# Head scores of the float32 half on 64 rows, with three banks, and later second maxima

## The chip, the cores and the metric

The kernel runs on the 8 cores of one Trainium2 chip. Each batch row (two of them) belongs to four cores; each core computes everything it needs for 256 of the row's 1024 tokens, and the cores don't talk to each other. The metric is the device time of the slowest core: a median of 299.88 us over three runs (299.80 to 299.98).

## The reference, cut to what matters

Two layers over x of 2 x 1024 x 128. Layer 0 is a gated attention with one head plus two feed-forward nets. Layer 1 has two attentions side by side: one computed in bfloat16 on rows mixed by a small convolution, the other in float32, followed by a router and eight experts:

```python
q = split_heads(x @ Wq); k = split_heads(x @ Wk); v = split_heads(x @ Wv)   # 16 heads of 8
scores = jnp.einsum('bhqd,bhkd->bhqk', q, k) / jnp.sqrt(jnp.float32(HD))
ctx = jnp.einsum('bhqk,bhkd->bhqd', jax.nn.softmax(scores, axis=-1), v)
out1 = _layernorm(x + ctx @ Wo + bo, ln1_g, ln1_b)
# top-2 of 8 experts on out1, gelu(out1 @ We1) @ We2, weighted; _layernorm(out1 + acc)
```

All that this document speaks of is in layer 1's attention over heads (the head stage) and what stands beside it: the two attentions with 16 heads of 8 columns each, and the start of the router.

## The kernel before, in words

The five engines run programs written by hand; semaphores order them. The head stage treats the 16 heads of the float32 attention first (half a = 0, groups 0 to 3 of four heads), then those of the bfloat16 one (a = 1, groups 4 to 7). Each group has eight steps, one per tile of 128 keys: step t of 0 to 63 is group t // 8, key tile t % 8. Steps 0 to 31 are called the float32 half here, steps 32 to 63 the bfloat16 half.

**Operands.** Two heads share one slot of 128 rows: the even head (parity 0) has rows 0 to 63, the odd one rows 64 to 127. In the float32 half a number is split into three bfloat16 parts; the six products of parts that count are 6 x 8 = 48 rows of contraction, and three more rows carry the negated maximum of each query (against rows of ones in the keys). The queries of a head are kept with zeros in the other head's 64 rows, so that before the change a score matmul contracts all 128 rows.

**Maxima.** Softmax needs the maximum over all 1024 keys of each query first. `peak_scores` (L1163) multiplies 128 queries of one head with all keys, two matmuls of 512 columns into two PSUM banks; `find_peak` on VectorE (L676) reduces the 1024 columns. Each group has eight such maxima (four heads, two query tiles), n = 8g to 8g + 7, so there are 64. When the eight are there, GpSimd splits them into three bfloat16 parts (`split`, L1726 to L1730), TensorE turns them (`turn_maxima`, L1170), VectorE copies the result (`keep_turned`, L683) and SyncE writes it by DMA into the three rows of the query slots (L1842). This is called the turn of the group. The group's first score matmul waits for that DMA (`m_loaded`).

Maxima and turns go through a ring of two double banks (banks 0 and 1, 2 and 3) in a fixed order on both engines: the item at place i may start on TensorE when VectorE has finished item i - 2. `ring_plan` writes the order: eleven maxima ahead of step 0, then one in each step, and two in the steps of `TWO_PEAKS`, until all 64 are given. A group's turn stands three steps after its last maximum, at the latest four steps before its first step.

**One step.** In step t TensorE gives the scores of step t + 1 and the sums of step t, in this order: even scores (`key_scores`, L1185), a maximum, odd scores, a second maximum or a turn where the plan has one, the sums (L1198: four heads, each 32 columns of weights, value rows and a denominator at once; float32 in the first half, bfloat16 in the second). ScalarE takes the exponential of each parity's 128 x 512 scores from PSUM (L1598). The scores of number n = 2t + parity use banks 4 and 5 alternately, and banks 4, 5, 3 in turn from number `THREE_BANKS` on, when the ring has ended; each waits until the exponential that last read its bank is done.

**Beside the steps.** VectorE divides the first half's heads after step 36 (`heads_out`), takes the norm of out1 in steps 45 (`expert_norm`) and 47 (`expert_normed`, which needs a root from GpSimd), copies out1 turned at 49 (`keep_out1`, L714) and routes in steps 51 to 58. TensorE gathers at 36 (bank 6), projects at 39, turns out1 at 49, routes at 51 (L1225) and starts the first expert's matmuls at 52 (L1260, `UP_AT`), which needs the ring's banks 0 to 3 and so waits for the ring's end.

**SyncE's queue.** For each group in order it waits for the group's turn, writes the three rows, and then, after group 0, 1, 2 and 3, has other work before it looks at the next group: after group 1 the store and first part of the bfloat16 attention's operands, after group 2 the second part and 2 MB of expert weights (L1752), after group 3 the rest.

## Time and profile before

| what | value |
|---|---|
| median of three runs | 299.88 us |
| profiled execution, its own time | 299.73 us |
| its span (first to last instruction of the slowest core) | 297.9 us |
| spans of the eight cores | 296.9 to 297.9 us |
| TensorE, VectorE, ScalarE, GpSimd busy | 94%, 64%, 64%, 19% of the span |
| granted TensorE clock | 1.0 in every slice |
| head stage, start of the first and of the last score matmul | 167.6 and 263.2 us |
| score matmuls L1185 | 256, 275 ns mean |
| maxima on VectorE L676 | 64, 1220 ns mean |
| exponentials L1598 | 128, 600 ns mean |

A mean of one instruction holds its latency; matmuls follow each other faster than that, so the pace of TensorE is read from start to start. "Idle before" names what ended an engine's wait.

### The profile page before, as it was taken

To read this page: it belongs to the slowest core of one execution; us is meant where nothing else is said; L and a number is where in the kernel's file an instruction comes from. 1 tells how busy PE (TensorE), PEld (TensorE's weight loads), DVE (VectorE), ACT (ScalarE), POOL (GpSimd) and SP (SyncE) were. 2 spreads that over 40 slices of the span, in tenths; PEclk is the share of its full clock that TensorE was granted. 3 is DMA by queue.
4 is the path that set the end of the run, shared out by engine and by line. 5 is a ranking of instruction groups with operands and counts; after the bars stand their busy time and mean duration, and the time that the engine had idled before them with its cause. 6 is when DMAs were issued, how large, how long until landed. Compare 5 with 4: busy or idle time off the path is not lost.

```text
span 297.9 us, 4703 instructions; the slowest of 8 cores (296.9 to 297.9 us)
## 1 busy us (share of the span) xinstructions
PE 280.4 (94%) x1720; PEld 159.4 (53%) x1720; DVE 192.0 (64%) x360; ACT 190.7 (64%) x353; POOL 57.7 (19%) x96
## 2 busy tenths in 40 slices
PE   8999999989999999999799899999999899989993
PEld 3455554537545556787455434343344444459993
DVE  2967994989705401336997798887889983514215
ACT  2379876676626447426486367777779699984442
POOL 0093060030003603116001847110110120000000
PEclk9999999999999999999999999999999999999999
DMA  5994201000000000000126661047100000000000
GB/s 135 308 316 51 103 0 53 0 0 2 0 0 21 34 0 0 3 0 0 31 78 116 118 211 51 9 81 221 17 0 4 3 0 3 0 0 2 0 3 18
DMA packets 13495, 14.85 MB, mean 50 GB/s; under 512 B 5400, under 2 KB 10016, under 8 KB 13088
## 3 DMA queue, kind: packets, MB, share of 16 engines
q1 hardware_dynamic: 13472, 14.55, 18.8%
q8 instruction: 14, 0.23, 0.3%
q14 instruction: 9, 0.07, 0.1%
HBM read 13.06 MB, written 1.44 MB: 49 GB/s over the span
## 4 chain that ended last, share of the span: by engine, by line
PE 66%; DVE 18%; ACT 9%; issue 3%; DMA 1%; POOL 1%; DVEq 0%; ACTq 0%; POOLq 0%
PE ps L845 12%; PE ps L1163 8%; PE ps L1185 6%; DVE neg_m L676 6%; ACT qk L1598 6%; PE ps L1198 6%; PE ps L1260 5%; PE ps L836 5%; PE ps L1318 4%; PE ps L850 4%; PE ps L1012 3%; PE ps L990 3%; PE ps L942 1%; PE ps L1002 1%; DMA big<-in_L_attn_x 1%
## 5 line engine op out<-in xcount | busy, mean ns | idle before, releaser
L1598 ACT ACTIVATE qk<-ps 128x512 f32<-128x512 f32 (+1 forms) x128 | 73.5, 600 | 21.5 <-PE ps L1185 20.7
L676 DVE TENSOR_REDUCE neg_m<-ps 128x1 f32<-128x1024 f32 x64 | 75.8, 1220 | 10.4 <-PE ps L1163 10.1
L845 PE MATMUL ps<-we,wf 128*128 128x512 f32 x128 | 57.1, 594 | 0.0
L845 PEld LDWEIGHTS ps<-we,wf 128*128 128x128 f32 x128 | 23.5, 190 | 25.3 <-issue 24.9
L1344 ACT ACT_TABLE_LOAD x23 | 29.5, 1283 | 1.1 <-PEq L1935 0.7
L1185 PE MATMUL ps<-qslot,kslot 128*128 128x256 bf16 x128 | 24.4, 275 | 0.4 <-DMA qslot<-m_t 0.4
L1185 PE MATMUL ps<-qk,kslot 128*128 128x256 bf16 x128 | 23.0, 275 | 0.4
L1185 PEld LDWEIGHTS ps<-qslot,kslot 128*128 128x128 bf16 x128 | 10.0, 97 | 20.6 <-ACT qk L1598 9.9
L1198 PE MATMUL ps<-qk,wf 128*32 128x256 f32 x256 | 20.5, 390 | 0.0
L1634 ACT ACTIVATE qk<-ps,cols 128x256 f32<-128x256 f32 x32 | 12.8, 474 | 11.8 <-PE ps L1260 11.7
L1163 PE MATMUL ps<-kslot,qk 128*128 128x512 bf16 x64 | 19.1, 380 | 1.2 <-DVE neg_m L676 1.1
L1163 PE MATMUL ps<-kslot,qslot 128*128 128x512 bf16 x64 | 18.9, 380 | 0.8 <-DVE neg_m L676 0.7
L836 PE MATMUL ps<-big,wf 128*128 128x512 f32 x32 | 15.3, 604 | 2.7 <-issue 2.0
L799 DVE SCALAR_TENSOR_TENSOR stage<-ps,gates,stage 128x128 f32<-128x128 f32 x14 | 4.3, 346 | 19.0 <-PE ps L1318 19.0
L1726 POOL CAST m_split<-neg_m 128x8 bf16<-128x8 f32 x8 | 1.5, 189 | 77.4 <-DVE neg_m L676 77.4
L1260 PE MATMUL ps<-stage_t,we 128*128 128x256 f32 x64 | 16.4, 389 | 0.0
L593 DVE TENSOR_REDUCE nm<-ps 128x1 f32<-128x128 f32 (+7 forms) x8 | 6.1, 758 | 15.8 <-PE ps L992 15.7
L1318 PEld LDWEIGHTS ps<-we,qk 128*128 128x128 f32 x128 | 15.3, 192 | 0.3
L1318 PE MATMUL ps<-we,qk 128*128 128x128 f32 x128 | 15.4, 275 | 0.0
L1185 PEld LDWEIGHTS ps<-qk,kslot 128*128 128x128 bf16 x128 | 9.7, 98 | 10.5 <-ACT qk L1598 5.1
L1260 PEld LDWEIGHTS ps<-stage_t,we 128*128 128x128 f32 x64 | 11.2, 190 | 2.0 <-issue 0.4
L1198 PE MATMUL ps<-qk,big 128*32 128x256 bf16 x128 | 9.4, 283 | 1.9 <-ACT qk L1598 0.7
(241 smaller groups left out, 446.7 us busy)
## 6 DMA issues: line engine op xcount, KB each, us to landing
we<-in_L_ffn_We SPq DMA_DIRECT2D x2, 1024.0 KB, 7.7
wf<-in_wf SPq DMA_DIRECT2D x1, 1280.0 KB, 16.8
rot<-in_rot SPq DMA_DIRECT2D x1, 1024.0 KB, 12.0
wf<-in_wf SPq DMA_DIRECT2D x1, 1024.0 KB, 14.8
w<-in_w SPq DMA_DIRECT2D x1, 960.0 KB, 9.6
kp_dram<-big SPq DMA_DIRECT2D x12, 64.0 KB
kslot<-kp_dram SPq DMA_DIRECT2D x2, 384.0 KB, 6.0
w<-in_w SPq DMA_DIRECT2D x1, 580.0 KB, 14.3
```

Source lines behind the costliest of these rows:

```text
L676: v.tensor_reduce(neg_m[:, g % 2, at:at + 1], pair, AX.X, ALU.max, negate=True).then_inc(S["ring_free"], 1)
L836: ins = mm(ps[:, b, :], wf[:, WF[w] + fc * P:WF[w] + (fc + 1) * P], xn_t[:, blk(n)], start=True, stop=True)
L845: ins = mm(ps[:, bank, :], wf[:, at:at + P], src[:, blk(fc)], start=fc == 0, stop=fc == FC - 1)
L850: ins = mm(ps[:, bank, tile(j)], src[:, fc * BLK + j * P:fc * BLK + (j + 1) * P], weights[:, fc * D:(fc + 1) * D], start=fc == 0, stop=fc ...
L1163: ins = mm(ps[:, bank + f, :], qslot[a][:, own_slot(h), tile(qt)], kslot[a][:, h // 2, blk(f)], start=True, stop=True)
L1185: ins = mm(ps[:, score_bank(n), pair * OWN:(pair + 1) * OWN], kslot[a][:, h // 2, tile(s)], qslot[a][:, own_slot(h), :], start=True, stop= ...
L1198: ins = mm(ps[VW * i:VW * (i + 1), 7, 0:OWN], va[a][:, s, GH * (g % GROUPS) + i, :], probs_of(a, step, (i % 2) * 2 * OWN + (i // 2) * OWN, ...
L1260: ins = mm(ps[:, 2 * (e % 2) + half, m * OWN:(m + 1) * OWN], we1[:, at:at + P], o1_t, start=True, stop=True)
L1318: ins = mm(ps[:, bank, tile(j)], qk[:, e % 2, fc * OWN + j * P:fc * OWN + (j + 1) * P], we2[:, at:at + D], start=fc == 0, stop=fc == FC - 1)
L1344: nc.scalar.add_instruction(mybir.InstLoadActFuncSet(name=nc.get_next_instruction_name(), act_func_set_id=TABLES[name], ins=[], outs=[]))
L1598: fn(probs_of(a, step, par * 2 * OWN, 2 * OWN), ps[:, score_bank(n), :], ACT.Exp, scale=HEAD_SCALE[a]).then_inc(S["probs_done"], 1)
L1634: fn(qk[:, e % 2, fc * OWN:(fc + 1) * OWN], ps[:, 2 * (e % 2) + fc // 2, (fc % 2) * OWN:(fc % 2 + 1) * OWN], ACT.Gelu, bias=col("be1", e * ...
```

## The change

In the float32 half the two parities of a step are given together by a new function, `half_scores`: each matmul contracts only the 64 rows of its own head, even and odd alternate, and the two parities go to two different banks. Three banks (4, 5, 6) serve the scores up to number 65 (step 32), then two as before, and again three (4, 5, 3) from number 108 (step 54) instead of 98 (step 49). The table `SCORES_BEFORE` says how many exponentials each score waits for. Because bank 6 is used by the queries' convolution before and by the gathering at step 36 after, two waits are added. `TWO_PEAKS` keeps three of its eight steps: the last maximum falls to step 49 instead of 44, and the turns of the groups 2 to 7 to steps 12, 20, 28, 36, 44, 52 instead of 11, 18, 25, 31, 39, 47. On GpSimd the root for out1's norm now stands ahead of group 7's split.

```diff
--- before.py
+++ after.py
@@ -47,7 +47,8 @@
 N_PRODUCTS = 6
 MROW = N_PRODUCTS * HD
 VW = 32
-THREE_BANKS = 2 * 49
+THREE_BANKS = 2 * 54
+FREE_SIX = 2 * 33
 UP_AT = (52, 54, 57, 60)
 EPS0, EPS1 = 1e-5, 1e-6
@@ -64,7 +65,7 @@
 AHEAD = 11
 FILLS = (1, 1, 0, 1, 1, 0, 1, 2, 0, 0, 0, 0)
 CONV_AT = {2: ("keys", 1), 5: ("values", 0), 7: ("values", 1), 9: ("queries", 0)}
-TWO_PEAKS = (0, 1, 3, 7, 12, 17, 22, 27)
+TWO_PEAKS = (0, 1, 3)
 TURN_AFTER, TURN_BEFORE = 3, 4
 HEAD_SCALE = (1.0 / math.sqrt(HD), 1.0 / 2.828125)
@@ -75,6 +76,20 @@
+def score_banks():
+    banks, before, last = [], [], {}
+    for n in range(2 * KT * ALL_G):
+        bank = ((4, 5, 6)[n % 3] if n < FREE_SIX else 4 + n % 2 if n < THREE_BANKS else (4, 5, 3)[(n - THREE_BANKS + 2) % 3])
+        banks.append(bank)
+        before.append(last.get(bank, -1) + 1)
+        last[bank] = n
+    return banks, before
+SCORE_BANKS, SCORES_BEFORE = score_banks()
 def parts(kind, n, first=0, end=FC):
@@ -368,7 +383,7 @@
         def score_bank(n):
-            return 4 + n % 2 if n < THREE_BANKS else (4, 5, 3)[(n - THREE_BANKS + 2) % 3]
+            return SCORE_BANKS[n]
         def slot_bank(i):
@@ -1176,8 +1191,10 @@
                 a, n = g // GROUPS, 2 * (KT * g + s) + par
                 if s == par == 0:
                     pe.wait_ge(m_loaded[g % 2], 32 * (g // 2 + 1))
-                if n >= 2:
-                    pe.wait_ge(S["probs_done"], n - 1 if n < THREE_BANKS else n - 2)
+                if SCORES_BEFORE[n]:
+                    pe.wait_ge(S["probs_done"], SCORES_BEFORE[n])
+                if n == 2:
+                    pe.wait_ge(S["bq_kept"], 1)
                 if n == THREE_BANKS:
                     pe.wait_ge(S["ring_free"], ring.n)
                 for pair in range(GH // 2):
@@ -1185,6 +1202,25 @@
                     ins = mm(ps[:, score_bank(n), pair * OWN:(pair + 1) * OWN], kslot[a][:, h // 2, tile(s)],
                              qslot[a][:, own_slot(h), :], start=True, stop=True)
                 ins.then_inc(S["scores_ready"], 1)
+            def half_scores(g, s):
+                n = 2 * (KT * g + s)
+                if s == 0:
+                    pe.wait_ge(m_loaded[g % 2], 32 * (g // 2 + 1))
+                if n == 2:
+                    pe.wait_ge(S["bq_kept"], 1)
+                for par in range(2):
+                    if SCORES_BEFORE[n + par]:
+                        pe.wait_ge(S["probs_done"], SCORES_BEFORE[n + par])
+                for pair in range(GH // 2):
+                    for par in range(2):
+                        h = GH * g + 2 * pair + par
+                        half = slice(64 * par, 64 * (par + 1))
+                        ins = mm(ps[:, score_bank(n + par), pair * OWN:(pair + 1) * OWN], kslot[0][half, h // 2, tile(s)],
+                                 qslot[0][half, own_slot(h), :], start=True, stop=True)
+                        if pair == GH // 2 - 1:
+                            ins.then_inc(S["scores_ready"], 1)
             def sums(g, s):
@@ -1202,6 +1238,8 @@
             def gather(a):
                 pe.wait_ge(S["o_kept"], GROUPS * (a + 1))
+                if a == 0:
+                    pe.wait_ge(S["probs_done"], FREE_SIX)
                 pe.wait_ge(S["acc_ready" if a else "xb_ready"], 1)
                 for m, sel in enumerate(("sel_o", "sel_den")):
                     for g in range(GROUPS):
@@ -1283,8 +1321,7 @@
                         conv_queries()
             pe.wait_ge(S["lv_kept"], 2)
             pe.wait_ge(S["slots_kept"], len(SLOTS))
-            for par in range(2):
-                key_scores(0, 0, par)
+            half_scores(0, 0)
             for g in range(ALL_G):
                 for s in range(KT):
                     t = KT * g + s
@@ -1292,11 +1329,13 @@
                     first = 2 if t == 0 else 0
                     for item in RING_STEPS[t][:first]:
                         ring_work(*item)
-                    if ahead[0] < ALL_G:
+                    if ahead[0] < GROUPS:
+                        half_scores(*ahead)
+                    elif ahead[0] < ALL_G:
                         key_scores(*ahead, 0)
                     for item in RING_STEPS[t][first:first + 1]:
                         ring_work(*item)
-                    if ahead[0] < ALL_G:
+                    if GROUPS <= ahead[0] < ALL_G:
                         key_scores(*ahead, 1)
                     for item in RING_STEPS[t][first + 1:]:
                         ring_work(*item)
@@ -1731,6 +1770,8 @@
                 pool.wait_ge(S["m_split_ready"], n + 1)
             for n in range(ALL_G):
+                if n == ALL_G - 1:
+                    inverse_root(0, "o_var", 1, EPS1, "o_rs", OT)
                 split(n)
                 if n == 0:
                     pool.wait_ge(S["l_n"], 1 + BT)
@@ -1741,10 +1782,6 @@
                     clear_queries()
                     pool.wait_ge(S["m2_kept"], 1 + BT)
                     own_rows(x1_own, x_tok).then_inc(S["x1_own_ready"], 1)
-                if n == ALL_G - 1:
-                    inverse_root(0, "o_var", 1, EPS1, "o_rs", OT)
         @block.sync
         def _(sp):
```

## Rows read from the trace of the kernel before

**Rows 1.** Busy us by stage: length, PE, PEld, DVE, ACT, POOL (instructions), clock, DMA share, GB/s.

```profile
178.28:189.78 11.50, 11.43 (x105) 4.73 (x102) 9.61 (x10) 8.56 (x15) 6.83 (x13) 1.00 0.15 38
189.78:210.63 20.85, 20.25 (x180) 8.31 (x176) 17.74 (x18) 14.61 (x26) 1.94 (x10) 1.00 0.44 112
210.63:223.81 13.18, 12.99 (x121) 5.42 (x117) 11.26 (x11) 9.88 (x18) 0.97 (x5) 1.00 0.05 7
223.81:228.96 5.15, 4.96 (x45) 2.34 (x41) 4.57 (x6) 4.78 (x10) 0.00 (x0) 1.00 0.01 3
228.96:242.59 13.63, 12.49 (x115) 6.22 (x111) 12.90 (x13) 11.07 (x20) 0.97 (x5) 1.00 0.01 2
242.59:250.64 8.05, 7.23 (x67) 3.29 (x64) 4.04 (x12) 7.81 (x16) 1.93 (x7) 1.00 0.00 1
```

**Rows 2.** TensorE in order of time, float32 half: start, us, engine, line, operation, [idle before].

```profile
186.10 0.64 PE L1198 MATMUL ps<-qk,wf 128*32 128x256 f32 x8
186.68 0.39 PE L1185 MATMUL ps<-qslot,kslot 128*128 128x256 bf16 x2
186.90 0.59 PE L1163 MATMUL ps<-kslot,qslot 128*128 128x512 bf16 x2
187.34 0.38 PE L1185 MATMUL ps<-qslot,kslot 128*128 128x256 bf16 x2
187.65 0.64 PE L1198 MATMUL ps<-qk,wf 128*32 128x256 f32 x8
```

**Rows 3.** VectorE in order of time, bfloat16 half, steps 36 to 50.

```profile
233.30 3.47 DVE L676 TENSOR_REDUCE neg_m<-ps 128x1 f32<-128x1024 f32 x3
...
237.47 6.01 DVE L676 TENSOR_REDUCE neg_m<-ps 128x1 f32<-128x1024 f32 x5 [0.58 <-PE ps L1163]
243.40 0.41 DVE L703 TENSOR_TENSOR big<-big,ps 128x256 f32<-128x256 f32 x1
...
244.37 0.25 DVE L393 BATCH_NORM_AGGREGATE mv<-st 128x2 f32<-128x6 f32 x2
...
246.05 0.60 DVE L398 TENSOR_SCALAR stage<-big,mv,rs 128x128 f32<-128x128 f32 x2 [0.24 <-POOL rs L1666]
...
247.15 0.43 DVE L710 TENSOR_TENSOR stage_t<-stage,rows 128x256 f32<-128x256 f32 x1
248.53 0.42 DVE L714 COPY stage_t<-ps 128x256 f32<-128x256 f32 x1 [0.96 <-PE ps L829]
```

**Rows 4.** TensorE in order of time, bfloat16 half.

```profile
227.54 0.29 PE L1198 MATMUL ps<-qk,big 128*32 128x256 bf16 x4
227.76 0.39 PE L1185 MATMUL ps<-qk,kslot 128*128 128x256 bf16 x2
...
250.17 0.61 PE L1225 MATMUL ps<-w,stage_t 128*128 128x8 f32 x4
```

**Rows 5.** VectorE in order of time around group 2's turn.

```profile
189.08 1.22 DVE L676 TENSOR_REDUCE neg_m<-ps 128x1 f32<-128x1024 f32 x1 [0.32 <-PE ps L1163]
190.22 0.20 DVE L683 COPY m_t<-ps 24x128 bf16<-24x128 bf16 x1
191.00 2.35 DVE L676 TENSOR_REDUCE neg_m<-ps 128x1 f32<-128x1024 f32 x2 [0.58 <-PE ps L1163]
```

**Rows 6.** VectorE and TensorE in order of time, from group 1's turn.

```profile
178.61 0.20 DVE L683 COPY m_t<-ps 24x128 bf16<-24x128 bf16 x1
...
181.61 0.39 PE L1185 MATMUL ps<-qslot,kslot 128*128 128x256 bf16 x2
```

**Rows 7.** SyncE's queue in order of time: issues of DMAs.

```profile
196.31 1.38 SPq L1752 DMA_DIRECT2D we<-in_L_ffn_We  x2
202.79 1.57 SPq L1842 DMA_DIRECT2D qslot<-m_t  x2
```

**Rows 8.** DMA issues of 195 to 209: times, KB each, median us to landing.

```profile
we<-in_L_ffn_We SPq DMA_DIRECT2D x1, 0.5 KB, 10.3
```

**Rows 9.** GpSimd in order of time, the end of group 7's split.

```profile
244.69 0.19 POOL L1730 CAST m_split<-m_rest 128x8 bf16<-128x8 f32 x1
```

## The prediction

> **What bounds the kernel now.** I read the profile in this order: the stages by engine, then each engine's list of instructions through one step, then SyncE's list and the DMA issues. Only the head stage is touched. Its first score matmul of step t is a mark that can be found in TensorE's list; by these marks [rows 1] cut it: steps 5 to 11, 12 to 23, 24 to 31 (float32 half), 32 to 35, 36 to 44, 45 to 51 (bfloat16 half). In the float32 half TensorE is busy nearly throughout (11.43 of 11.50 us) while VectorE and ScalarE are not. One step there [rows 2] is a closed sequence: even scores 0.22 (186.68 to 186.90), a maximum's matmuls 0.44, odd scores 0.31, sums 0.57 to 0.58; together 1.54 to 1.55. No other engine's wait stands in it: TensorE's own stream sets the pace. In steps 36 to 44 it is another picture: VectorE is busy 12.90 of 13.63 us, and its maxima follow each other at 6.01 / 5 = 1.20 us [rows 1, 3]. From 45 to 51, where the maxima have ended, VectorE works 4.04 of 8.05 us.
>
> **Half scores.** Four matmuls of 256 columns stay four, but each uses 64 rows and the two halves of the array alternate. Two full ones took 0.22, so 0.11 each. If the halves work side by side, four take 0.22; one after the other, 0.44. The nearest row is that of the sums in the bfloat16 half [rows 4]: four matmuls of 256 columns in four column strips take 0.22 from first to next mark, where four at 0.11 in series would be 0.44. Strips of columns do work side by side, so I take 0.22 for strips of rows, and keep 0.44. What changes as well is the form: scores with 64 rows are now followed by a maximum with 128. The price of a change of form is in [rows 2]: the odd scores, the same work as the even ones, take 0.31 in front of the 32-column sums, 0.09 more. Before, a step has two changes (into the sums, out of them); after, three. Between 0 and 0.09 I take 0.09. Step after: 0.22 + 0.09 + 0.44 + 0.09 + 0.57 = 1.41, against 1.54.
>
> The Trainium skill's page TensorEngine Tiling (Array Packing), section Key Properties, says that changing the tiling mode drains the engine; no run here shows it for 64 rows, and without it the step would be 1.32, a rival below. Its page TensorE: Matmul & The Clock Gate, section Measured speedup vs the span model, has 3.07 times for four row tiles; an estimate from it, the same efficiency for two tiles, gives 0.28 for the scores and 1.47 for the step.
>
> The other waits of the new order cost nothing as long as the step is over 1.2: with three banks a pair of scores needs the exponential of the even half of the step before. That starts some 0.5 after the step's first score matmul and takes 0.6, so it ends about 1.1 to 1.2 into a step of 1.41. The waits for bank 6 (queries kept, 66 exponentials before the gathering at step 36) are met long before.
>
> **Second maxima.** Those of steps 7, 12, 17, 22 and 27 go; each cost 0.44 on TensorE [rows 2]. The peaks of every group end later, so all turns from group 2 on fall on the latest step allowed, four ahead of use: 12, 20, 28, 36, 44, 52 instead of 11, 18, 25, 31, 39, 47. Group 1 stays at 4.
>
> A turn costs a stall: its bank of the ring sits between two maxima, so the next maximum's matmuls wait until the reduction before the turn is done. In [rows 5] that reduction runs 189.08 to 190.30, the copy follows, and VectorE then idles 0.58. In the new step (start 0): matmuls of the maximum 0.31 to 0.91, reduction 0.95 to 2.17, copy 2.17. The next maximum would be due at 1.43 + 0.31 = 1.74 and comes at 2.25: a stall of 0.5.
>
> The turned rows must then land before the group's first scores, three steps later. Group 1 shows how long that takes at most: copy at 178.61, scores at 181.61 without a wait for the DMA [rows 6], so 3.0. After a turn at 0 the scores are due at 3 x 1.41 + 0.5 = 4.7 and the rows are there at 2.17 + 3.0 = 5.2: a stall of 0.45.
>
> **Float32 half, by the marks of before.** Steps 0 to 4 have eight maxima and are VectorE's in both kernels; step 5 starts at about 178.1 instead of 178.28. Step 5 1.55 (its maximum still waits for VectorE), step 6 1.41, rows of group 1 at 178.45 + 3.0 = 181.45, then five steps of 1.41: step 12 at 188.5 (189.78 before, **gain 1.3**).
>
> Steps 12 to 23 hold the trap. SyncE's queue runs in order: rows of group 2, conv loads, 2 MB of expert weights, rows of group 3. The weights are issued at 196.31 and land by 207.2: the second of them takes 10.3 from its issue at about 196.9 [rows 7, 8]. That is 17.0 after the copy of group 2 at 190.22 [rows 5]. The rows of group 3 are issued at 202.79, in the middle of it; before, nobody missed them until step 23. After, the copy of group 2 is at 188.5 + 2.2 = 190.7, so the weights end at about 207.7 and I put the rows of group 3 at 208.1. TensorE arrives at step 23 at 188.5 + 6.6 (four steps with turn and landing) + 5.6 + 3.35 + 1.41 = 205.5. It waits 2.6 us. Step 24 begins at 208.1 + 1.4 = 209.5 (210.63 before): the gain is 1.1, no more than at step 12.
>
> The Trainium skill's page DMA: Bandwidth & Descriptors, section Queues, rings and completion order, says that each DMA engine consumes one ring's descriptors in order. By that the rows stay behind the weights; no view here gives their landing, only that they weren't waited for.
>
> Steps 24 to 31: 5.64 + 6.6 = 12.2 against 13.18 [rows 1]. Step 32 begins at 221.75 instead of 223.81: **gain 2.1**.
>
> **Bfloat16 half.** Steps 32 to 35 lose the after-effect of the turn at 31: 4 x 1.20 = 4.8 against 5.15, gain 0.35. From the start of step 36 VectorE has no slack. Before, maxima start again at 233.30, after the heads' division, 4.34 into step 36 [rows 3]; with the copy of group 5 ahead it is 4.6. Then stand in its queue thirteen maxima (37 to 49) where there were eight: 13 x 1.20 = 15.6; the copy of group 6 with its idle time, 0.2 + 0.58; the norm's first part 1.25 (243.40 to 244.62) and second part 1.6 (246.05 to 247.58). The sum is 23.9, then out1's copy 0.42 [rows 3]: 24.3. The router matmuls of step 51 wait for that copy and take 0.47 (250.17 to 250.64, [rows 4]): step 52 begins 24.9 into step 36, before it was 13.63 + 8.05 = 21.68. **Loss 3.2.** The check from the other side: 6.0 of maxima and 0.8 of copy against 4.0 idle in steps 45 to 51 loses at least 2.8.
>
> Group 7's turn at step 52 needs GpSimd's split, which ends 1.4 after the last maximum (237.47 + 6.01 to 244.88, [rows 3, 9]), so at 25.3 instead of 25.1 when TensorE could take it; with its own matmul and the change of form **loss 0.4**. Its copy must precede the expert's first matmul, which comes later anyway; its rows land 3.0 after, about when step 55 asks. GpSimd's root ahead of that split is free: after group 6's split GpSimd has nothing else to do. Three banks from 54 instead of 49: no cost, VectorE holds steps 49 to 51.
>
> **Sum.** -2.1 - 0.35 + 3.2 + 0.4 = +1.2 us. The profiled execution took 299.73 (span 297.9, 1.8 around it), 0.15 under the median: 300.9 to 301.1, I say 301.0.
>
> **Rivals.**
> - *Halves in series*: the change then brings no time at all. Step 0.44 + 0.09 + 0.44 + 0.09 + 0.57 = 1.63; by the same marks step 12 at 189.6, rows of group 3 at 209.2, step 32 at about 224.3: 2.6 more, **303.6**. For it: no row shows halves side by side. Against: the column strips.
> - *No price for the change of form*: step 1.32, step 12 at 188.05, step 24 at 209.0, step 32 at 220.75: **300.0**.
> - *The other side: group 3's rows pass the weights.* Its place is step 23, it decides if they land before 205.5. At 202.9 + 3.0 = 205.9, step 24 begins at 207.3: 2.2 less, **298.8**. For it: the DMA engines are not all held to the end, and before nothing waited there. Against: one queue. With the cheap change of form added, step 23 is at 205.0 and step 32 at 218.1: **297.4**.
> - *The float32 half falls to VectorE's pitch*, 1.22 per step (no drain out of the sums either): the rows of group 1 and the weights still hold steps 7 and 23, so step 24 begins at 208.4; steps 24 to 31 take 4.9 + 2.17 + 3.0 + 1.22 = 11.3, step 32 at 219.7, 2.05 less: **298.9**.
>
> **How the numbers follow.** Within 0.2% (0.6 us) is about what a measurement can't tell from no change: 299.3 to 300.5. Forecast 0.42, of it 0.04 under 300.5 (its own range 300.2 to 302.2); series 0.10; no price for the form 0.15, of it 0.13 same and 0.02 faster; rows that pass 0.16; VectorE's pitch 0.10; something else 0.07, of it 0.03 faster. Faster 0.02 + 0.16 + 0.10 + 0.03 = 0.31, same 0.17, slower 0.38 + 0.10 + 0.04 = 0.52. The range reaches down to 297.9, which leaves out the rival with two gains, and up to 303.2, where part of the series case is left out.
>
> **What would show it.** Regular float32 steps at 1.41 (1.63 or 1.32 by the rivals); the second 64-row matmul starting with the first; a wait of TensorE's scores for a DMA of the turned rows at step 23 of 2 to 3 us; VectorE without gaps from step 36 to 49 and the router's matmuls waiting for out1's copy. I am wrong if step 23 waits for nothing, if the step is under 1.3, or if step 52 begins less than 23 us after step 36.

## The result, and the profile after

The changed kernel takes **303.12 us** (median; 302.46 to 303.72), the kernel before took 299.93 us (299.80 to 300.17) beside it: a ratio of 1.0108, 95% interval 1.0096 to 1.0119. It is slower by some 3.2 us. The profiled execution took 303.72 us; its slowest core is core 1, with a span of 301.9 us, where core 7 with 297.9 us was the slowest before. Spans and granted clocks by core, changed kernel:

```profile
core 0: 296.2 us, clock 1.000
core 1: 301.9 us, clock 0.986
...
core 7: 300.5 us, clock 0.990
```

This view divides the cores: four (0, 2, 4, 6) take 295.4 to 296.3 us, less than any core of before (296.9 to 297.9), and four (1, 3, 5, 7) take 300.1 to 301.9, more than any. So in this execution the change gains on one half of the cores and loses on the other, and the slowest sets the time. In the three other executions the slowest core was 1, 5 and 5 (301.3, 301.3 and 300.7 us), but core 3 took 298.4, 298.4 and 295.4: which cores lose is not fixed. The stages that answer to [rows 1], core 1 of the changed kernel, with steps 12 to 31 cut into four (steps 12 to 21, step 22 with its wait, steps 23 to 25, steps 26 to 31; same columns):

```profile
178.69:189.07 10.38, 10.15 (x102) 2.69 (x99) 8.34 (x9) 7.80 (x15) 7.00 (x13) 1.00 0.17 42
189.07:204.51 15.44, 14.63 (x147) 3.92 (x144) 12.49 (x13) 11.34 (x22) 0.97 (x5) 1.00 0.33 89
204.51:208.87 4.36, 1.50 (x19) 0.39 (x16) 1.98 (x2) 1.08 (x2) 0.00 (x0) 0.93 0.78 207
208.87:215.85 6.98, 6.98 (x42) 1.35 (x43) 2.91 (x3) 3.64 (x7) 0.00 (x0) 0.55 0.14 17
215.85:225.19 9.34, 8.90 (x90) 2.63 (x86) 7.69 (x8) 6.49 (x12) 0.97 (x5) 1.00 0.01 3
225.19:230.19 5.00, 4.85 (x44) 2.41 (x41) 4.45 (x5) 4.68 (x10) 0.97 (x5) 1.00 0.00 2
230.19:254.14 23.95, 21.59 (x188) 10.69 (x185) 22.36 (x29) 19.67 (x35) 2.51 (x10) 1.00 0.01 1
```

Two rows stand out: the third, where TensorE works 1.50 of 4.36 us while the DMA engines are 78% busy, and the fourth, where it works without a gap and the granted clock is 0.55 (half of full speed from 208.27 to 215.10). The same stretch on core 0, steps 12 to 21, step 22, steps 23 to 31:

```profile
188.67:204.13 15.46, 14.63 (x147) 3.93 (x144) 12.49 (x13) 11.34 (x22) 0.97 (x5) 1.00 0.47 143
204.13:205.80 1.67, 1.50 (x18) 0.38 (x16) 1.46 (x2) 1.08 (x2) 0.00 (x0) 1.00 0.06 14
205.80:219.43 13.63, 13.18 (x127) 3.77 (x128) 11.12 (x11) 10.08 (x19) 0.98 (x5) 1.00 0.11 14
```

There step 22 takes 1.67 us and the clock stays at 1.00. With the step marks of all stages (before: core 7; forecast: the marks of the prediction):

| steps | before | forecast | after, core 1 | after, core 0 |
|---|---|---|---|---|
| 5 to 11 | 11.50 | 10.4 | 10.38 | 10.39 |
| 12 to 23 | 20.85 | 21.0 | 22.32 | 18.56 |
| 24 to 31 | 13.18 | 12.25 | 13.80 | 12.20 |
| 32 to 35 | 5.15 | 4.8 | 5.00 | 5.01 |
| 36 to 51 | 21.68 | 24.9 | 23.95 | 23.95 |
| 52 | 1.29 | 1.7 | 1.77 | 1.77 |
| sum | 73.65 | 75.05 | 77.22 | 71.88 |

The sums account for the spans. Core 1 has 3.57 more than before and starts step 5 later by 0.41 (178.69 against 178.28): 3.98, its span is longer by 4.0. Core 0 starts step 5 at the same time and has 1.77 less: its span is shorter by 1.7. Less than 0.1 us of either is left for the rest of the kernel.

**The regular float32 step.** TensorE of the changed kernel, core 1, in order of time; it answers to [rows 2]:

```profile
184.21 0.64 PE L1234 MATMUL ps<-qk,wf 128*32 128x256 f32 x8
184.78 0.39 PE L1220 MATMUL ps<-qslot,kslot 64*128 64x256 bf16 x4
185.10 0.60 PE L1178 MATMUL ps<-kslot,qslot 128*128 128x512 bf16 x2
185.64 0.64 PE L1234 MATMUL ps<-qk,wf 128*32 128x256 f32 x8
186.21 0.39 PE L1220 MATMUL ps<-qslot,kslot 64*128 64x256 bf16 x4
...
205.37 0.64 PE L1234 MATMUL ps<-qk,wf 128*32 128x256 f32 x8
208.87 0.61 PE L1220 MATMUL ps<-qslot,kslot 64*128 64x256 bf16 x4 [2.86 <-DMA qslot<-m_t]
209.41 1.03 PE L1178 MATMUL ps<-kslot,qk 128*128 128x512 bf16 x2
210.37 1.08 PE L1234 MATMUL ps<-qk,wf 128*32 128x256 f32 x8
211.39 0.61 PE L1220 MATMUL ps<-qslot,kslot 64*128 64x256 bf16 x4
...
215.85 0.39 PE L1220 MATMUL ps<-qslot,kslot 64*128 64x256 bf16 x4
```

From scores to scores 184.78 to 186.21: 1.43 us, where it was 1.54. All four score matmuls take 0.32 to the next mark, the maximum 0.54, the sums 0.57. The second part of the fence is the loss. At step 23 TensorE waits 2.86 us for the turned rows of group 3; then the same instructions take nearly twice as long (four scores 0.54 to the next mark instead of 0.32, the maximum 0.96 instead of 0.54, the sums 1.02 instead of 0.57): steps of 2.52, 2.52 and 1.94 us, until the clock is back ahead of 215.85. Three steps at 1.43 would be 4.29 instead of 6.98: **2.69 us** for the clock.

What the rows of group 3 waited for is in the chain of waits of the same core (start, us, what), from VectorE's copy of the turned maxima to the scores:

```profile
203.26 0.21 DVE m_t L698
...
203.49 1.31 SPq L1879
...
204.85 3.98 DMA qslot<-m_t
...
208.87 0.61 PE ps L1220 x4
```

The DMA, of a few KB, is in flight for 3.98 us. The DMA issues of that stretch (195 to 210) say what stands ahead of it in the queue, 10.7 us from issue to landing [rows 8]:

```profile
we<-in_L_ffn_We SPq DMA_DIRECT2D x1, 0.5 KB, 10.7
```

By the semaphore records the weights end at 208.54 on core 1, 17.4 us after group 2's copy (191.18), and the rows land at 208.82, 0.28 later. On core 0 the same 2 MB end at 204.74, 14.0 after the copy (190.78), and the rows land at 205.75, 2.87 after their own copy (202.88): TensorE waits 0.17 there. The other cores waited 2.82 to 3.27 us (3, 5, 7) and 0.17 to 0.19 (2, 4, 6).

**The bfloat16 half.** VectorE, core 1, in order of time; it answers to [rows 3]:

```profile
234.64 3.48 DVE L691 TENSOR_REDUCE neg_m<-ps 128x1 f32<-128x1024 f32 x3
238.28 6.01 DVE L691 TENSOR_REDUCE neg_m<-ps 128x1 f32<-128x1024 f32 x5 [0.17 <-PE ps L1178]
244.21 0.20 DVE L698 COPY m_t<-ps 24x128 bf16<-24x128 bf16 x1
245.00 1.23 DVE L691 TENSOR_REDUCE neg_m<-ps 128x1 f32<-128x1024 f32 x1 [0.58 <-PE ps L1178]
...
250.94 2.35 DVE L691 TENSOR_REDUCE neg_m<-ps 128x1 f32<-128x1024 f32 x2
253.21 0.41 DVE L729 COPY stage_t<-ps 128x256 f32<-128x256 f32 x1
```

VectorE has two short gaps from 234.64 to 253.62 and no other. TensorE's router matmuls wait for the copy of out1 that ends then, and group 7's turn, one step on, waits for GpSimd's split:

```profile
253.67 0.61 PE L1263 MATMUL ps<-w,stage_t 128*128 128x8 f32 x4
...
254.67 0.23 PE L1185 MATMUL ps<-ident_b,m_split 128*24 128x128 bf16 x1 [0.15 <-POOL m_split L1769]
```

**A second fall of the clock.** Core 3, the 4 us up to 253.58 and the 3.4 us behind it (columns as in [rows 1]):

```profile
249.50:253.58 4.08, 3.43 (x32) 1.64 (x30) 3.05 (x7) 2.89 (x6) 0.97 (x5) 1.00 0.00 0
253.58:257.00 3.42, 3.42 (x22) 1.75 (x18) 0.39 (x3) 2.04 (x5) 0.00 (x0) 0.50 0.03 7
```

No long wait stands ahead of it: TensorE has only short gaps there, the longest 0.31 us, and works 3.43 of 4.08 us. Core 1 works the same share in the same place (3.44 of 4.08) and stays at 1.00. The fall costs 1.2 us: the expert's first two groups of matmuls (L1298) start 3.56 us apart on core 3, 2.37 on core 1.

### The profile page after: what moved, and what is told of

It reads as the page before. It is cut to its first block, busy times and chain, and to the rows that moved or that the text cites. A ratio compares the mean times of both kernels' runs of the same rounds, so it can differ in the third digit from the quotient of the medians.

```text
span 301.9 us, 4730 instructions; the slowest of 8 cores (295.4 to 301.9 us)
## 1 busy us (share of the span) xinstructions
PE 279.7 (93%) x1720; PEld 151.7 (50%) x1720; DVE 192.3 (64%) x360; ACT 188.1 (62%) x353; POOL 57.7 (19%) x96
## 4 chain that ended last, share of the span: by engine, by line
PE 60%; DVE 21%; ACT 6%; DMA 5%; issue 4%; POOL 1%; SPq 1%; DVEq 0%; ACTq 0%; POOLq 0%
PE ps L860 11%; DVE neg_m L691 8%; PE ps L1178 7%; PE ps L1298 5%; PE ps L851 5%; PE ps L1357 4%; PE ps L865 4%; PE ps L1234 4%; ACT qk L1637 3%; PE ps L1027 3%; PE ps L1005 3%; DMA qslot<-m_t 2%; PE ps L1220 2%; PE ps L1202 1%; DMA big<-in_L_attn_x 1%
## 5 line engine op out<-in xcount | busy, mean ns | idle before, releaser
L1637 ACT ACTIVATE qk<-ps 128x512 f32<-128x512 f32 (+1 forms) x128 | 71.0, 597 | 27.4 <-PE ps L1220 19.8
L860 PEld LDWEIGHTS ps<-we,wf 128*128 128x128 f32 x128 | 23.5, 190 | 25.3 <-issue 24.9
L1178 PE MATMUL ps<-kslot,qk 128*128 128x512 bf16 x64 | 20.4, 402 | 1.7 <-DVE neg_m L691 1.7
L1234 PE MATMUL ps<-qk,wf 128*32 128x256 f32 x256 | 21.3, 406 | 0.0
L851 PE MATMUL ps<-big,wf 128*128 128x512 f32 x32 | 15.3, 604 | 2.7 <-issue 2.0
L1220 PE MATMUL ps<-qslot,kslot 64*128 64x256 bf16 x128 | 13.2, 286 | 3.9 <-DMA qslot<-m_t 3.6
L1298 PE MATMUL ps<-stage_t,we 128*128 128x256 f32 x64 | 16.4, 389 | 0.0
L1357 PEld LDWEIGHTS ps<-we,qk 128*128 128x128 f32 x128 | 15.3, 192 | 0.3
L1220 PEld LDWEIGHTS ps<-qslot,kslot 64*128 64x128 bf16 x128 | 3.8, 95 | 18.1 <-ACT qk L1637 11.7
L1298 PEld LDWEIGHTS ps<-stage_t,we 128*128 128x128 f32 x64 | 11.2, 190 | 2.0 <-issue 0.4
L1234 PEld LDWEIGHTS ps<-qk,wf 128*32 128x32 f32 x256 | 5.2, 110 | 12.6 <-issue 8.0
## 6 DMA issues: line engine op xcount, KB each, us to landing
wf<-in_wf SPq DMA_DIRECT2D x1, 1024.0 KB, 14.9
```

The costliest lines, as they stand in the source:

```text
L851: ins = mm(ps[:, b, :], wf[:, WF[w] + fc * P:WF[w] + (fc + 1) * P], xn_t[:, blk(n)], start=True, stop=True)
L860: ins = mm(ps[:, bank, :], wf[:, at:at + P], src[:, blk(fc)], start=fc == 0, stop=fc == FC - 1)
L1178: ins = mm(ps[:, bank + f, :], qslot[a][:, own_slot(h), tile(qt)], kslot[a][:, h // 2, blk(f)], start=True, stop=True)
L1220: ins = mm(ps[:, score_bank(n + par), pair * OWN:(pair + 1) * OWN], kslot[0][half, h // 2, tile(s)], qslot[0][half, own_slot(h), :], start ...
L1234: ins = mm(ps[VW * i:VW * (i + 1), 7, 0:OWN], va[a][:, s, GH * (g % GROUPS) + i, :], probs_of(a, step, (i % 2) * 2 * OWN + (i // 2) * OWN, ...
L1298: ins = mm(ps[:, 2 * (e % 2) + half, m * OWN:(m + 1) * OWN], we1[:, at:at + P], o1_t, start=True, stop=True)
```

## The experiments

The theory after the result: the new order makes TensorE wait at step 23 for rows that stand behind the weights, and having stood still it runs at half clock for some us; the rest of the change is a gain in the float32 half and a loss in the bfloat16 half. The rivals: the slow steps come from the 64-row matmuls themselves, or the longer span comes from the late maxima alone.

**The weights behind group 3's rows** (changed kernel; in SyncE's order the loads move one group on):

```diff
                 elif g == 2:
                     load_conv(1)
-                    sp.wait_ge(S["y_ready"], BLOCKS)
-                    load_first_layers(half)
-                    load_second_layers(0)
                 elif g == 3:
+                    sp.wait_ge(S["y_ready"], BLOCKS)
+                    load_first_layers(half)
+                    load_second_layers(0)
                     load_conv(2)
```

> The changed kernel with one thing moved: SyncE issues the 2 MB of expert weights behind the rows of group 3 instead of ahead of them. Theory 1 (the wait): on the cores 1, 3, 5 and 7 TensorE stands still at step 23 for the rows of group 3 that queue behind the weights, and after this standing still its clock is granted at half. Then here no core waits more than 0.5 us at step 23, no core has a clock under 1.0 in the head stage, all spans are 295 to 297 us as those of cores 0, 2, 4, 6 were, and the time is 297.5 to 298.5. Theory 2 (the half rows): matmuls on 64 rows work the array less and the clock falls for that. Then it still falls on some cores for 3 to 7 us, and the time stays over 300.

Measured 304.32 us against 299.56 before, ratio 1.016 (1.0137 to 1.0183). Step 23 lost its wait (step 22 1.58 us), but no time was won. TensorE of core 7, in order of time:

```profile
222.41 0.61 PE L1202 MATMUL ps<-qk,kslot 128*128 128x256 bf16 x2 [4.32 <-DMA qk<-m_t]
222.81 1.06 PE L1178 MATMUL ps<-kslot,qk 128*128 128x512 bf16 x2
```

The wait has moved on by eight steps: now group 4's rows stand behind weights and operand loads, TensorE waits 4.32 us at step 31 and works at half clock behind it. I had priced the move by the queue ahead of group 3 alone and had not asked what stands ahead of group 4.

**The wait filled** (changed kernel; 13 matmuls of 512 columns into the banks that the scores will overwrite, ahead of the wait at step 23, which is moved behind them):

```diff
-                if s == 0:
+                if s == 0 and g < 3:
                     pe.wait_ge(m_loaded[g % 2], 32 * (g // 2 + 1))
...
+                if (g, s) == (3, 0):
+                    for i in range(13):
+                        mm(ps[:, score_bank(n + i % 2), :], kslot[0][:, 4, 0:P],
+                           kslot[0][:, 4, 0:512], start=True, stop=True)
+                    pe.wait_ge(m_loaded[g % 2], 32 * (g // 2 + 1))
```

> The changed kernel with 13 extra matmuls of 512 columns on 128 rows ahead of the wait at step 23 (their results are overwritten): 13 x 0.22 = 2.8 us of work in the place of the wait. Theory 1: the cores 1, 3, 5, 7 wait 0 to 0.5 us more, their clock stays at 1.0, steps 23 to 25 take 1.43 again; their spans come to 298 to 299.5; cores 0, 2, 4, 6 become 2.8 longer, to 298 to 299; the time is 300 to 301.5. Theory 2: the clock falls all the same, time 302 to 304.

Measured 301.29 us (one run) against 299.56, spans 297.8 to 299.5 us; the odd cores no longer stand apart. Core 7, TensorE in order of time, then the stages (columns as in [rows 1]) of step 22 with the filling and of the five steps behind it:

```profile
204.98 2.98 PE L1218 MATMUL ps<-kslot 128*128 128x512 bf16 x13
207.90 0.39 PE L1224 MATMUL ps<-qslot,kslot 64*128 64x256 bf16 x4
208.22 0.60 PE L1178 MATMUL ps<-kslot,qk 128*128 128x512 bf16 x2
```

```profile
203.55:207.90 4.35, 4.35 (x33) 1.58 (x29) 1.99 (x2) 1.09 (x2) 0.00 (x0) 1.00 0.74 189
207.90:215.05 7.15, 7.15 (x71) 1.92 (x71) 5.36 (x5) 5.63 (x11) 0.97 (x5) 1.00 0.14 17
```

The scores come as late as ever (4.35 us after the mark of step 22; 4.31 on this core of the changed kernel), but with TensorE busy in between the clock stays at 1.00 and the next steps are 1.43 us; from 204 to 216 it is 1.00 on all eight cores. Idleness ahead, and nothing in the steps themselves, is what the lower clock at step 23 follows. The even cores, and core 5, whose weights came early in this run, lose by it, as they had no wait to fill. The 299.5 us of core 7 hold a second fall, for 3.4 us from 251.56.

**Full rows, and a wait** (kernel before, scores of 128 rows; the scores given in step 20 are held until the weights have landed):

```diff
+                if (g, s, par) == (2, 5, 0):
+                    pe.wait_ge(landed["we2"], 32)
```

> The kernel before, scores on all 128 rows, with one wait added: TensorE holds the scores given in step 20 until all expert weights have landed. Cores 1, 3, 5, 7 stand still about 3.2 us there, the others 0.5. Theory 1: the clock falls on cores 1, 3, 5, 7 alone, and they lose 1 to 3 us on top of 3.2: spans 302 to 304, time 303.5 to 306. Theory 2: the clock stays at 1.0 with full rows, and the loss is the 3.2 alone: time about 303.

Measured 306.51 us (one run). TensorE of core 7:

```profile
208.19 0.61 PE L1187 MATMUL ps<-qslot,kslot 128*128 128x256 bf16 x2 [4.02 <-DMA we<-in_L_ffn_We]
208.59 1.06 PE L1163 MATMUL ps<-kslot,qk 128*128 128x512 bf16 x2
```

After 4.02 us of waiting the maximum takes 1.06 instead of 0.59 [rows 2], and two steps take 2.84 and 2.83 instead of 1.54. In this run cores 0, 3, 5 and 7 had the late weights and the lower clock; on core 1 the wait was 1.46 us and the clock did not fall. So full rows show it too: the rival that blames the 64-row matmuls falls.

**The half scores alone** (changed kernel with the eight second maxima, the turns, the third bank and GpSimd's order of before):

```diff
-THREE_BANKS = 2 * 54
+THREE_BANKS = 2 * 49
-TWO_PEAKS = (0, 1, 3)
+TWO_PEAKS = (0, 1, 3, 7, 12, 17, 22, 27)
...
-                if n == ALL_G - 1:
-                    inverse_root(0, "o_var", 1, EPS1, "o_rs", OT)
                 split(n)
...
+                if n == ALL_G - 1:
+                    inverse_root(0, "o_var", 1, EPS1, "o_rs", OT)
```

> Half scores with six banks' order alone: the eight second maxima, the turns, the three banks from step 49 and GpSimd's order are those of the kernel before. Theory 1 with my sum: regular steps 1.43, second maxima 0.44 each, the rows of group 3 waited for by 0.5 to 1.2 us on cores 1, 3, 5, 7 and no fall of the clock; the bfloat16 half as before, 24.5 us from step 32 to 50; time 296.5 to 298. Rival (the late maxima cost nothing in the bfloat16 half): the time is not under that of the changed kernel without its wait, 298 or more.

Measured **298.04 us** against 299.56, ratio 0.9952 (0.9934 to 0.997): faster than both kernels. Core 7, steps 12 to 23, 24 to 31 and 36 to 51 (columns as in [rows 1]):

```profile
189.15:209.15 20.00, 19.02 (x180) 5.09 (x177) 17.64 (x18) 13.33 (x26) 1.79 (x10) 1.00 0.44 116
209.15:221.72 12.57, 12.20 (x120) 3.52 (x117) 11.34 (x11) 9.17 (x18) 1.12 (x6) 1.00 0.05 7
226.87:248.56 21.69, 19.73 (x178) 9.52 (x175) 16.94 (x24) 18.91 (x35) 2.91 (x12) 1.00 0.01 1
```

0.85 and 0.61 us less than [rows 1] in the float32 half, and 21.69 from step 36 to 52, as before. The rows of group 3 landed at 207.45 and were asked for at 207.72: the wait is near, but the second maxima, kept, spend on the way what would be waited for.

**The late maxima alone** (kernel before with the changed plan, scores of 128 rows): the lines of the last diff the other way round, in the kernel before.

> The kernel before with the late second maxima alone (three second maxima, turns at 12, 20, 28, 36, 44, 52, three banks from step 54, GpSimd's order), scores on 128 rows. By my sum: steps 1.54, five second maxima less in the float32 half (-2.1 us), cores 1, 3, 5, 7 wait at step 23 for 1.5 to 2 us, the bfloat16 half from step 36 to 52 takes 23.9 instead of 21.7 and step 52 0.5 more; without the wait spans of 298 to 299, cores 1, 3, 5, 7 at 300 and, if the clock falls after that wait, 301 to 302. Rival (half scores are what the longer bfloat16 half comes from): steps 36 to 52 take 21.7 as before.

Measured 301.49 us (one run) against 299.67. Core 1, steps 36 to 51, and TensorE at step 23:

```profile
227.97:251.91 23.94, 21.59 (x188) 10.68 (x185) 22.35 (x29) 19.67 (x35) 2.51 (x10) 1.00 0.00 1
```

```profile
208.69 0.39 PE L1185 MATMUL ps<-qslot,kslot 128*128 128x256 bf16 x2 [1.77 <-DMA qslot<-m_t]
```

The longer bfloat16 half (23.94, to a hundredth that of the changed kernel) belongs to the late maxima. So does a wait at step 23; behind its 1.77 us, the longest of that run at this place, the granted clock stayed at 1.00 (208.69 to 216.40). Only with both parts does TensorE come early enough to wait 2.2 us and more. The second fall shows here too, with full rows: cores 2, 4 and 5 were at half clock for 3.4 us from about 251.

**Even, even, odd, odd** (changed kernel; the four score matmuls of a step not alternated):

```diff
-                for pair in range(GH // 2):
-                    for par in range(2):
+                for par in range(2):
+                    for pair in range(GH // 2):
```

> The changed kernel with the four half scores of a step in the order even, even, odd, odd instead of alternately. If two halves of the array work side by side when neighbours in the list differ in parity, only the second and third overlap now: 0.33 instead of 0.22, steps of 1.53 to 1.55 instead of 1.43. If the order doesn't matter (the halves overlap anyway, or the saving has another cause such as the third bank), steps stay at 1.43. The time itself is disturbed by the wait at step 23, so the step is what is read.

Measured 303.00 us (one run); the expected longer step did not come. TensorE of core 0:

```profile
185.57 0.39 PE L1220 MATMUL ps<-qslot,kslot 64*128 64x256 bf16 x4
...
187.00 0.40 PE L1220 MATMUL ps<-qslot,kslot 64*128 64x256 bf16 x4
```

The step is 1.43 us in either order. In this run's records the first two of the four start 5 to 6 ns apart, and neither of them carries the increment that the program gives to the second matmul of each half: TensorE began the first odd matmul ahead of the second even one. That the halves alternate is no condition.

**The weights on ScalarE's queue** (changed kernel; the same two 1 MB loads issued by ScalarE after its steps 13 and 15 instead of by SyncE after group 2):

```diff
                 elif g == 2:
                     load_conv(1)
-                    sp.wait_ge(S["y_ready"], BLOCKS)
-                    load_first_layers(half)
-                    load_second_layers(0)
...
+                    if KT * g + s == 13:
+                        act.wait_ge(S["y_ready"], BLOCKS)
+                        nc.scalar.dma_start(...).then_inc(landed["we1"], 16)
+                    if KT * g + s == 15:
+                        nc.scalar.dma_start(...).then_inc(landed["we2"], 16)
```

> The changed kernel with the 2 MB of expert weights issued from ScalarE's DMA queue (after its steps 13 and 15) instead of SyncE's. Moving them behind the rows of group 3 only moved the wait to the rows of group 4. Theory A (one queue): the rows stand behind the weights and the conv loads because they share SyncE's queue; then in a queue of their own the weights hold nobody up: rows land about 3 us after their copy on all cores, no core waits over 0.5 us at steps 23 and 31, the clock stays at 1.0, odd and even cores agree, spans 295.5 to 297, time 297.7 to 298.7 (1 us of ScalarE for the two issues hidden). Theory B (busy DMA engines): the rows are late on any queue while the 16 engines move the weights; then cores 1, 3, 5, 7 still wait 1.5 us or more, the clock falls there and the time is over 300.

Measured 305.35 us against 299.67, ratio 1.0185 (1.0169 to 1.02). TensorE of core 6:

```profile
198.81 0.61 PE L1220 MATMUL ps<-qslot,kslot 64*128 64x256 bf16 x4 [5.26 <-DMA qslot<-m_t]
```

The first load was issued at 190.72 and landed at 198.21; group 2's rows, issued on SyncE's queue from 191.03, landed at 198.76, 8.0 us after their copy instead of 2.8. On four cores (1, 2, 4, 6) the rows landed 0.4 to 0.6 us behind that load, on the other four 0.4 to 1.6 us ahead of its end (core 0: 195.85, the load 197.41), but nowhere less than 5.1 us after their copy. So a queue of its own does not keep the rows from being late. That the DMA engines, busy with the load, hold them is the reading that is left; no run shows it by itself. "One queue" was too narrow a reason, in my prediction too.

**The loads split** (changed kernel; 1 MB after group 2 as it was, the other behind group 3's rows):

```diff
                 elif g == 2:
...
                     load_first_layers(half)
-                    load_second_layers(0)
                 elif g == 3:
+                    load_second_layers(0)
                     load_conv(2)
```

> The changed kernel, its 2 MB of weights cut in two on SyncE's queue: the first MB stays behind the operands of group 1 (where the whole stood), the second is issued behind the rows of group 3. What is late then is never more than 1 MB. If the time after the change is lost to the transfer in front of the rows and to the clock that falls after that standing still, no core waits over 0.5 us at steps 23 and 31, the clock stays at 1.0 in the head stage, all cores have the spans of the undisturbed ones (295.3 to 296.5) and the time is 297.3 to 298.5, faster than before by 0.5 to 0.8%. If the odd cores are slow for another reason, they stay at 300.

Measured 299.45 us against 299.78, ratio 0.9991 (0.998 to 1.0002). Step 23 no longer waits, the clock there stays at 1.00 on all cores, and the profiled run's spans are 295.0 to 297.2. Two things are left. One is the second fall of the clock: core 1 is at half clock for 3.4 us from 248.90, which costs it 1.1 us (first two expert groups 3.46 us apart instead of 2.37). The other is a wait at step 31, worst on core 7:

```profile
218.89 0.39 PE L1202 MATMUL ps<-qk,kslot 128*128 128x256 bf16 x2 [1.68 <-DMA qk<-m_t]
```

So some 3.5 us of the changed kernel's 303.12 (the two ratios differ by 0.0117) go with the wait for the 2 MB and the clock behind it. I had expected a gain on the kernel before and got none that can be told from nothing.

**Two maxima moved instead of five.** First half scores alone, with the second maxima of steps 22 and 27 moved on and GpSimd's root behind group 7's split, as before (the diff is against half scores alone):

```diff
-TWO_PEAKS = (0, 1, 3, 7, 12, 17, 22, 27)
+TWO_PEAKS = (0, 1, 3, 7, 12, 17)
-THREE_BANKS = 2 * 49
+THREE_BANKS = 2 * 51
```

> Half scores with two of the five second maxima moved on (steps 0, 1, 3, 7, 12, 17 keep theirs; last maximum at step 46, three banks from step 51). By the sum two second maxima less save 0.9 in the float32 half; VectorE has 4 us idle in steps 45 to 51, so two more maxima (2.4) and their turn cost 0.5 to 1 there: 297.6 to 298.2, within 0.3 of half scores alone. Rival (each late maximum costs its whole 1.2 us in the bfloat16 half): 299.5.

Measured 304.22 us against 299.67, ratio 1.0155 (1.0125 to 1.0184): a miss. VectorE of core 7:

```profile
248.17 0.60 DVE L413 TENSOR_SCALAR stage<-big,mv,rs 128x128 f32<-128x128 f32 x2 [2.56 <-POOL rs L1705]
```

Group 7's split, moved later, now stood ahead of the root on GpSimd; the norm's second part waited 2.56 us for it, TensorE idled, and from 248 to 258 the granted clock of that core was 0.51; all eight cores were at half clock for 6.8 or 10.2 us there. I had dropped the root's new place as free of effect; it is what keeps the changed kernel from this. Then the changed kernel with this plan (and so with the root ahead of the split) and the loads split as above:

> The same with two of the five second maxima moved on instead of five (steps 0, 1, 3, 7, 12, 17), three banks from step 51, the root ahead of group 7's split as in the changed kernel. With the root behind the split the out1 norm of step 47 stood behind the last maximum of step 46 and its split, and steps 49 to 54 lost 5 to 6 us. If that order is the cause, steps 46 to 52 take 8 to 9 us here and the time is 297 to 298; if two late maxima cost that by themselves, steps 49 to 54 stay long and the time is over 300.

Measured 300.18 us against 299.78, ratio 1.0011 (1.0002 to 1.0021). The big wait is gone, a smaller one is left on every core, for the split itself; core 6:

```profile
246.27 0.23 PE L1185 MATMUL ps<-ident_b,m_split 128*24 128x128 bf16 x1 [0.89 <-POOL m_split L1769]
```

On that core the granted clock was 0.63 from 244.98 to 254.29; on cores 1, 3 and 4, with the same wait (0.89), it stayed at 1.00. So the root's place explains part of the miss (the loads were split as well, so how large a part is not shown), and no other split of the maxima that I tried beats the plan of before.

## Why the prediction was right or wrong

The forecast was 301.0 us and slower; measured were 303.12. The direction and most of its steps hold; the step that failed is what follows the wait at step 23, where the sum has nothing for TensorE's clock.

- **The step.** 1.41 forecast, 1.43 measured. Halves side by side: at step 11 of core 0 the first two score matmuls start 3 ns apart (187.240 and 187.243), the next two at 187.359 and 187.363. *Halves in series* (1.63), *no price for the form* (1.32) and *VectorE's pitch* (1.22) fall with it. The scores' 0.32 to the next mark against 0.22 is read as the third change of form at 0.10, where I took 0.09 (the second pair starts 0.12 after the first; with two pairs at 0.12 the change is 0.08). The third bank was not tried without the half rows; the starts 3 ns apart show the saving in the matmuls themselves. The rule of the Trainium skill's page TensorEngine Tiling (Array Packing), section Key Properties, that a change of mode drains the engine, agrees with that 0.08 to 0.10. The estimate from the Trainium skill's page TensorE: Matmul & The Clock Gate, section Measured speedup vs the span model (1.47), came out 0.04 high. The Trainium skill's page TensorE: Matmul & The Clock Gate states under The mechanism that matmuls start strictly in the order of the program. The run of even, even, odd, odd does not agree (the first odd matmul 5 to 6 ns behind the first even one), and the measurement decides.
- **Steps 5 to 11.** 10.4 forecast (178.1 to 188.5), 10.38 measured.
- **Step 23.** A wait of 2.6 us for the rows of group 3, rows at 208.1; measured 2.86 and 208.82. Core 1 reached step 12 later by 0.57 and the weights took 17.4 instead of 17.0. The step was right in its place, cause and size, for half of the cores: I had worked with core 7 of before, where the weights ended 17.0 after group 2's copy, and did not look at a second core; core 6 of before has 14.1 (203.29 after 189.16). The words "I am wrong if step 23 waits for nothing" fit four cores of eight. On them the case of *the rows pass the weights* came about, though nothing passed: the weights had ended. Its time, 298.8, is near what these cores would give (296.2 and 1.8 around it: 298.0).
- **The term that was missing: TensorE's clock.** My sum ended the wait with its 2.6 us. In [rows 1] the clock is 1.00 throughout, and I carried that over to a kernel in which TensorE stands still. Measured: 0.55 over 6.98 us, 2.69 us more than at full clock, on core 1; the filled wait takes the fall away, and the held kernel of before shows it with full rows. The Trainium skill's page TensorE: Matmul & The Clock Gate, section HAM oscillation — how this bites in real kernels, describes a matmul kernel that falls out of full clock at each wait for a DMA; the runs here agree for waits of 2.20 to 5.28 us, with two exceptions told below.
- **Steps 24 to 31.** 12.25 forecast; 13.80, of it 2.52 + 1.94 - 2 x 1.43 = 1.60 for the clock: 12.20 without, as on core 0.
- **Steps 32 to 35.** 4.8 forecast, 5.00 measured; the 0.2 was not followed up.
- **Steps 36 to 51.** 24.9 forecast, 23.95 measured: mechanism right (VectorE's queue, then the copy, then the router), the term over-sized by 0.95. The maxima restart 4.45 into step 36, not 4.6. Thirteen maxima at 1.20 were 15.6; the row of five follows in 5.93, and all thirteen take 15.05 and a gap of 0.17. The norm's parts, 1.25 and 1.6 in my sum as they stood before with gaps of their own, take 1.13 and 1.43. The rest is rounding up in my own addition: its terms give 24.7, not 24.9. The second fall of the clock, which core 3 shows, has no term in the sum either. Step 52: 1.77, that is 0.48 more, where I had 0.4, and the wait for GpSimd's split stands in the trace.

From the forecast to core 1: +0.77 for the late rows, +2.69 for the clock, +0.2 in steps 32 to 35, -0.95 and +0.1 in the bfloat16 half: +2.8. The forecast less 1.8 around it is a span of 299.2; measured 301.9. Two misses of opposite sign, one of them a missing term, lie behind a time that is inside the range by 0.1 us; its upper bound was chosen with *halves in series* in view, which did not come about, so that it held is luck. As to *the other side*: without the wait and the clock the change would be faster, by 1.5 to 2 us, going by the spans of the even cores (no run reached that time with these late maxima: the split loads came to 299.45); and the half scores without the late maxima reach 298.04 by another way, at about the same spans (295.0 to 296.0). The late maxima bring 2.3 us in the float32 half of a core that doesn't wait (step 32 at 219.43 instead of 221.72) and cost 2.3 + 0.5 later: no gain at their best, and the wait besides.

Left open: why one core of a neighbouring pair has its weights 3 us later (in the changed kernel 0.9 of it lies ahead of the issue, 6.1 us after the copy on core 1 and 5.2 on core 0, the rest in the transfer, 11.3 and 8.8 us), and why it is not always the odd one; what decides, among waits of 2.2 to 2.9 us, whether the clock falls; and what brings the second fall on some cores.

## What to carry over

Price a new wait of TensorE twice: by its length, and by what the work behind it costs at half clock, for the clock column of a profile without the wait says nothing of it. Before a landing time goes into a sum, read it on every core, as the slowest one sets the time. Work moved out of a stage that one of its engines bounds into a stage that the other bounds comes back there: the five maxima brought 2.3 us on the cores that don't wait, and cost 2.8.

## What the runs showed of the hardware that was not expected

- Granted clock after standing still: TensorE waited 2.82 to 3.27 us on cores 1, 3, 5, 7 of the changed kernel and then ran at half clock, for 3.4 us (3, 5, 7) or 6.8 us (core 1). In all profiled runs, from step 12 on, 24 waits of the score matmuls for a DMA took 2.20 to 5.28 us; half clock followed 22 of them, beginning during the wait or up to 1.6 us behind it. After the 15 waits of 0.74 to 1.77 us it did not. The two exceptions waited 2.94 us (core 0 of the run with ScalarE's queue) and 2.81 us (core 1 of even, even, odd, odd), while 2.20 us on core 7 of the latter was enough, so the length of the wait alone does not decide.
- The clock also fell without a long wait, between 249 and 254 us, where TensorE worked 3.4 of 4.1 us in short pieces: on core 3 of the changed kernel, core 7 of the filled wait, core 1 of the split loads, cores 2, 4, 5 of the late maxima alone and core 7 of even, even, odd, odd. It did so only in runs with late maxima, and not on every core of these.
- Neighbouring cores: the same 2 MB end about 14.2 us after group 2's copy on one core of a pair and 17.3 on the other, before (14.1 to 14.2 and 17.0 to 17.4) and after (14.0 to 14.9 and 17.2 to 17.6). It was the odd core in both, but core 0 instead of 1 in the held kernel of before (17.4 and 15.3) and core 6 instead of 7 in the late maxima alone (16.7 and 15.2).
- Two matmuls on different halves of the array start 3 to 6 ns apart even where the program has another one of the same half between them.
- Small transfers issued behind a large one are late on another engine's queue as well: 5.1 (core 5) to 8.0 us (core 6) from copy to landing, instead of 2.8.
